# Pair products: loads moved to ScalarE's queue, one block of the split moved to VectorE, fields loaded eight pairs ahead

**Trace summary.** How to read it: one execution, slowest core, us unless ns; L and a number is a source line. 1 busy time by engine, 2 the same in 40 slices (tenths; PEclk the granted TensorE clock), 3 DMA queues, 4 the chain that set the end, 5 groups by cost and what they waited for, 6 DMA issues and landing times.

```text
span 853.9 us, 8981 instructions
## 1 busy us (share of the span) xinstructions
PE 793.1 (93%) x3312; PEld 607.3 (71%) x3312; DVE 632.6 (74%) x279; ACT 137.1 (16%) x377; POOL 250.7 (29%) x380
## 2 busy tenths in 40 slices
PE   5989899899999999999999999998998989979994
PEld 3766677667677776777777677776776767767772
DVE  1767686778787787878878787887877867867884
ACT  3321120110120111120200112101111110110111
POOL 6653323331323313131231313113113132131123
PEclk9999999999999999999999999999999999999998
DMA  8899999999999999999999999999999999999998
GB/s 332 330 425 398 397 373 390 411 391 391 406 384 424 398 418 394 414 394 423 394 398 395 413 408 395 427 395 405 407 370 373 397 389 369 401 362 343 423 426 372
DMA packets 54476, 336.40 MB, mean 394 GB/s; under 512 B 6049, under 2 KB 6049, under 8 KB 15905
## 3 DMA queue, kind: packets, MB, share of 16 engines
q1 hardware_dynamic: 54432, 335.83, 99.0%
HBM read 46.40 MB, written 289.41 MB: 393 GB/s over the span
## 4 chain that ended last, share of the span: by engine, by line
PE 72%; POOL 9%; issue 8%; DMA 6%; DVE 2%; ACT 1%; SPq 1%; DVEq 0%; POOLq 0%; ACTq 0%
PE prod_ps L232 25%; PE prod_ps L233 23%; PE prod_ps L234 23%; POOL x_lo L200 8%; DMA out_dram<-page 4%; DMA page<-x_dram 2%; DVE page L294 2%; POOL w_lo L192 1%; ACT w_hi L245 0%; SPq L142 0%; ACT x_hi L258 0%; DVE page L298 0%; SPq L155 0%; DVEq L105 0%; SPq L149 0%
## 5 line engine op out<-in xcount | busy, mean ns | idle before, releaser
L294 DVE TENSOR_TENSOR page<-prod_ps,page 128x2048 f32<-128x2048 f32 x275 | 630.3, 2292 | 211.3 <-PE prod_ps L234 191.7
L232 PE MATMUL prod_ps<-x_hi,w_hi 128*128 128x512 f32 x1104 | 450.1, 408 | 49.6 <-POOL x_lo L200 27.9
L233 PE MATMUL prod_ps<-x_lo,w_hi 128*128 128x512 f32 x1104 | 435.4, 394 | 0.0
L234 PE MATMUL prod_ps<-x_hi,w_lo 128*128 128x512 f32 x1104 | 434.7, 394 | 0.0
L232 PEld LDWEIGHTS prod_ps<-x_hi,w_hi 128*128 128x128 f32 x1104 | 208.7, 189 | 154.8 <-issue 60.7
L192 POOL TENSOR_TENSOR w_lo<-w_sb,w_hi 128x128 fp32r<-128x128 f32 x276 | 127.1, 461 | 513.1 <-ACT w_hi L245 510.4
L234 PEld LDWEIGHTS prod_ps<-x_hi,w_lo 128*128 128x128 f32 x1104 | 209.5, 190 | 47.1
L233 PEld LDWEIGHTS prod_ps<-x_lo,w_hi 128*128 128x128 f32 x1104 | 209.4, 190 | 33.0
L245 ACT CAST w_hi<-w_sb 128x128 fp32r<-128x128 f32 x276 | 82.4, 299 | 622.4 <-PE prod_ps L234 621.8
L200 POOL TENSOR_TENSOR x_lo<-page,x_hi 128x512 fp32r<-128x512 f32 x100 | 126.2, 1283 | 77.6 <-ACT x_hi L258 68.8
L258 ACT CAST x_hi<-page 128x512 fp32r<-128x512 f32 x100 | 58.6, 618 | 78.9 <-DMA page<-x_dram 70.2
## 6 DMA issues: line engine op xcount, KB each, us to landing
out_dram<-page SPq DMA_DIRECT2D x275, 1024.0 KB, 6.2
page<-x_dram SPq DMA_DIRECT2D x26, 1024.0 KB, 9.4
w_sb<-w_dram SPq DMA_DIRECT2D x69, 256.0 KB, 6.3
page<-x_dram SPq DMA_DIRECT2D x4, 256.0 KB, 4.5
out_dram<-page SPq DMA_DIRECT2D x4, 256.0 KB, 8.5
```

What stands on the lines that cost most here:

```text
L232: nc.tensor.matmul(prods[:, cols(b)], hi[:], x_hi[g % X_SLOTS][:], start=True, stop=False)
L233: nc.tensor.matmul(prods[:, cols(b)], hi[:], x_lo[g % X_SLOTS][:], start=False, stop=False)
L234: nc.tensor.matmul(prods[:, cols(b)], lo[:], x_hi[g % X_SLOTS][:], start=False, stop=True).then_inc(prod_ready, 1)
L294: nc.vector.tensor_tensor(page[k][:], prod_ps[q % 2][:], src[:], ALU.mult).then_inc(piece_done, 1)
```

**Old kernel.**

| | kernel before |
|---|---|
| median of three runs | 856.33 us |
| the profiled execution | 855.74 us, span 853.9 us |
| TensorE matmul busy | 793.1 us (93%) |
| VectorE busy | 632.6 us (74%) |
| GpSimd busy | 250.7 us (29%) |
| ScalarE busy | 137.1 us (16%) |
| HBM read / written | 46.40 MB / 289.41 MB, 393 GB/s over the span |
| q1's packets, share of 16 DMA engines | 99.0% |
| store of a page (1024 KB), median from issue to landing | 6.2 us |
| load of a page (1024 KB), median from issue to landing | 9.4 us |

**Task.**

```python
# r_x: (2048, 24, 128), W: (276, 128, 128)
pairs = np.array(list(itertools.combinations(range(24), 2)))
pi, pj = pairs[:, 0], pairs[:, 1]
xi = x[:, pi, :]
xj = x[:, pj, :]
p = jnp.einsum('bpe,pef->bpf', xi, W) * xj     # (2048, 276, 128)
```

**Modification.** Three things change. All loads behind the first ones (fields and weight chunks) are issued by ScalarE, in its own program order, with the waits for free pages there; SyncE issues the first loads and all stores. The low part of block 2 of every row's field is made by VectorE, ahead of the product of the row's last pair, instead of by GpSimd; TensorE waits for it on a semaphore of its own. A row's field is loaded eight pairs ahead of the row instead of five, which also puts the field of one more row among the very first loads.

```diff
--- before.py
+++ after.py
@@ -12,7 +12,10 @@
 W_CHUNK = 4
 W_SLOTS = 4
 SPLIT_SLOTS = 3
-X_AHEAD = 5
+
+POOL_BLOCKS = (0, 1, 3)
+DVE_BLOCK = 2
+X_AHEAD = 8
 
 
 class Plan:
@@ -56,7 +59,7 @@
         self.page_stores = []
         stores = [0] * PAGES
         gone, freed = {}, {}
-        self.load_after, self.piece_after = {}, []
+        self.load_after, self.load_freed, self.piece_after = {}, {}, []
         for q in range(n):
             if q:
                 page = self.piece_page[q - 1]
@@ -68,6 +71,7 @@
                 page = free.pop(0)
                 self.field_page[f, nth] = page
                 self.load_after[f, nth] = stores[page]
+                self.load_freed[f, nth] = freed.pop(page, 0)
                 if f < STREAMED and nth == 1:
                     at = self.first[[i for i, _ in rows].index(f)]
                 else:
@@ -124,6 +128,7 @@
         w_split = sem("w_split")
         x_hi_ready = sem("x_hi_ready")
         x_split = sem("x_split")
+        x_split_dve = sem("x_split_dve")
         prod_ready = sem("prod_ready")
         piece_done = sem("piece_done")
         page_sent = [sem(f"page_sent{k}") for k in range(PAGES)]
@@ -137,16 +142,11 @@
         @block.sync
         def _(sp):
             def load_w(c):
-                if c >= W_SLOTS:
-                    sp.wait_ge(w_split, W_CHUNK * (c - W_SLOTS + 1))
                 sp.dma_start(w_sb[c % W_SLOTS][:], w[:, c * W_CHUNK:(c + 1) * W_CHUNK, :]).then_inc(
                     w_loaded[c % W_SLOTS], 16)
 
             def load_x(f, nth):
-                k = plan.field_page[f, nth]
-                if plan.load_after[f, nth]:
-                    sp.wait_ge(page_sent[k], 16 * plan.load_after[f, nth])
-                sp.dma_start(page[k][:], x[f]).then_inc(x_loaded[f], 16)
+                sp.dma_start(page[plan.field_page[f, nth]][:], x[f]).then_inc(x_loaded[f], 16)
 
 
             first = plan.rows[0][0]
@@ -162,12 +162,6 @@
                 load_w(c)
 
             for q in range(PAIRS):
-                if q:
-                    for f, nth in plan.loads[q]:
-                        load_x(f, nth)
-                c = q // W_CHUNK + W_SLOTS - 1
-                if q % W_CHUNK == 1 and W_SLOTS <= c < CHUNKS:
-                    load_w(c)
                 k = plan.piece_page[q]
                 if q < PAIRS - 1:
                     sp.wait_ge(piece_done, q + 1)
@@ -203,7 +197,7 @@
             split_x(0, 0)
             for q in range(SPLIT_SLOTS - 1):
                 split_w(q)
-            for b in range(1, NB):
+            for b in POOL_BLOCKS[1:]:
                 split_x(0, b)
             for q in range(PAIRS):
                 if q + SPLIT_SLOTS - 1 < PAIRS:
@@ -228,7 +222,10 @@
                 for b in range(NB):
                     g = NB * r + b
                     if q == plan.first[r]:
-                        pe.wait_ge(x_split, g + 1)
+                        if b == DVE_BLOCK:
+                            pe.wait_ge(x_split_dve, r + 1)
+                        else:
+                            pe.wait_ge(x_split, len(POOL_BLOCKS) * r + POOL_BLOCKS.index(b) + 1)
                     nc.tensor.matmul(prods[:, cols(b)], hi[:], x_hi[g % X_SLOTS][:], start=True, stop=False)
                     nc.tensor.matmul(prods[:, cols(b)], hi[:], x_lo[g % X_SLOTS][:], start=False, stop=False)
                     nc.tensor.matmul(prods[:, cols(b)], lo[:], x_hi[g % X_SLOTS][:],
@@ -236,6 +233,20 @@
 
         @block.scalar
         def _(act):
+            def load_w(c):
+                act.wait_ge(w_split, W_CHUNK * (c - W_SLOTS + 1))
+                act.dma_start(w_sb[c % W_SLOTS][:], w[:, c * W_CHUNK:(c + 1) * W_CHUNK, :]).then_inc(
+                    w_loaded[c % W_SLOTS], 16)
+
+            def load_x(f, nth):
+                k = plan.field_page[f, nth]
+                if plan.load_after[f, nth]:
+                    act.wait_ge(page_sent[k], 16 * plan.load_after[f, nth])
+                if plan.load_freed[f, nth]:
+
+                    act.wait_ge(piece_done, plan.load_freed[f, nth])
+                act.dma_start(page[k][:], x[f]).then_inc(x_loaded[f], 16)
+
             def round_w(q):
                 c = q // W_CHUNK
                 if q % W_CHUNK == 0:
@@ -265,6 +276,12 @@
             for q in range(PAIRS):
                 if q + SPLIT_SLOTS - 1 < PAIRS:
                     round_w(q + SPLIT_SLOTS - 1)
+                if q:
+                    for f, nth in plan.loads[q]:
+                        load_x(f, nth)
+                c = q // W_CHUNK + W_SLOTS - 1
+                if q % W_CHUNK == 1 and W_SLOTS <= c < CHUNKS:
+                    load_w(c)
                 r = plan.row_of[q]
                 if r + 1 < ROWS:
                     early = max(plan.first[r], plan.last[r] - 1)
@@ -276,9 +293,20 @@
 
         @block.vector
         def _(dve):
+            def split_x(r, b):
+                g = NB * r + b
+                k = plan.field_page[plan.row_load(r)]
+                dve.wait_ge(x_hi_ready, g + 1)
+                nc.vector.tensor_tensor(x_lo[g % X_SLOTS][:], page[k][:, cols(b)],
+                                        x_hi[g % X_SLOTS][:].bitcast(f32), ALU.subtract).then_inc(x_split_dve, 1)
+
+            split_x(0, DVE_BLOCK)
 
             landed = {(plan.rows[0][0], 1)}
             for q in range(PAIRS):
+                r = plan.row_of[q]
+                if r + 1 < ROWS and q == plan.last[r]:
+                    split_x(r + 1, DVE_BLOCK)
                 f, nth = plan.field_load(q)
                 k, src = plan.piece_page[q], page[plan.field_page[f, nth]]
                 if (f, nth) not in landed:
```

**Forecast.** The prediction took TensorE to set the pace in the middle of the run, idle mostly waiting for x's low part at row switches. It summed 856 - 22 + 4 = 838 us, within 826 to 851.

**After the run.** The edit saved 2.5% of the run time.

The changed kernel takes 836.02 us (median of 4 runs, 833.61 to 838.44) against 857.44 us for the kernel before on the same chip: a ratio of 0.975, with a 95% interval of 0.9711 to 0.9788. Its profiled execution has a span of 834.8 us.

What follows compares the result with a forecast made beforehand.

Steps and rivals of the forecast that it cites:

- 4 us come back late in the run: Late in the run: scarce pages, a 1 MB load competing with stores, and ScalarE's issuing cost 4 us back.
- taking block 2 off GpSimd's chain of three blocks: At a row's switch: block 2 moves to VectorE, block 3 comes 1283 ns earlier; 22 of 27.9 us of waits removed.
- Loads issued sooner: Before a row's switch: loads issued sooner let block 0 be ready a pair earlier; no size of its own.
- 0.68 us for a block: VectorE's time for block 2, 25 times, some 17 us in all, fitting its idle time; delays each row's last product slightly.
- the rival named in the forecast: DMA engines already full; time won lengthens the store queue, scarce pages return it in three longer waits: about 860 us; slower 0.08.

**Why the time was right and its reason wrong.**

The forecast was 838 us within 826 to 851, and 836.02 us were measured. Its argument: when a new row of pairs begins, GpSimd makes the low part of three blocks in turn, TensorE waits for them, and moving one block to VectorE removes 22 of those 27.9 us; 4 us come back late in the run. The time was right; the cause that the forecast gave for it was wrong, and a second error hid the size of the first gain.

**The main cause.** The gain comes from issuing the later loads on ScalarE's queue instead of SyncE's. With nothing changed but the queue from which the later loads are issued, the kernel took 836.29 us, ratio 0.9751 (0.9729 to 0.9774) to the kernel before, the same as the whole change at 0.975. Before, a load was issued behind the store of the pair before and landed 9.4 us later, when the old row was nearly done. At the switch to the row that begins with pair 78 ScalarE waited 3.43 us for the field and GpSimd sat idle for 3.59 us; then four blocks at 1.3 us each had to pass through GpSimd while TensorE waited for one after the other. Issued by ScalarE, behind the end of the matmuls of the pair before, a load doesn't wait for that pair's product (2.29 us) and store, and it doesn't stand in the line of stores: with the queue alone fields land in 10.6 us where stores take 14.5 (median, 107 to 340 us). ScalarE's waits for fields fall from 70.2 to 34.4 us in 22 waits each, some 1.6 us a switch, and TensorE's wait for x's low part falls from 27.9 to 10.1 us.

**Step that failed: taking block 2 off GpSimd's chain of three blocks is the gain.** VectorE's part alone gave 857.91 us, ratio 1.0022 (0.9991 to 1.0052), and the kernel without VectorE's part, but with the loads' queue and lead, took 834.75 us. The forecast read the wait of TensorE for GpSimd (27.9 us) as the price of GpSimd's 1283 ns for a block, and did not ask what GpSimd had been waiting for. That stood in the same group of the profile: GpSimd was idle for 68.8 us before x's low part, ended by ScalarE's high part, and ScalarE for 70.2 us by the landing of fields. In the changed kernel ScalarE's wait for fields is 8.4 us:

```profile
ACT x_hi L269 <- PE prod_ps L231: 12.3, 23, 3.0
ACT x_hi L269 <- DMA page<-x_dram: 8.4, 4, 4.1
```

The last waiter and its direct releaser are one link; the cause was two links further back. Loads issued sooner were in the forecast only as a way to have block 0 ready earlier.

**What VectorE's part is worth.** Once fields land in time, it is worth something, but not at the end: the kernel with the queue and the lead but without it starts the product of pair 105 4.7 us later than the changed kernel, and is level at pair 190 (570.9 and 570.5 us). Its price was also undersized: 0.68 us for a block was estimated from a product of 512 columns, 995 ns were measured in the changed kernel. GpSimd's blocks went from 1283 to 1409 ns beside it.

**The eight pairs.** The lead (a field loaded eight pairs ahead of its row instead of five) is not needed beside the queue: with five pairs the kernel took 833.55 us. By itself, with all loads left in SyncE's queue, it brought some of the gain, 849.57 us, ratio 0.989 (0.9855 to 0.9925). In the shared queue the time from issue to landing of a field rose from 9.4 to 16.5 us as stores backed up, which used up most of the lead.

**Terms that were mis-sized: what is won early and what comes back.** The forecast took 22 us off and put 4 us back. In the profiled executions, by the start of each pair's product, the lead over the kernel before is 26.7 us at pair 105 and 14.5 us at the last pair, so 12.2 us were given back; behind the last product 4.6 us return, and the spans differ by 19.1 us. In net, 26.7 us were won and 7.6 us given back, where the forecast had 22 and 4: errors of 4.7 and 3.6 us that nearly cancel. That the sum met the time is luck.

It also came back elsewhere than the forecast had it, which put it late in the run. VectorE's waits for pages whose stores hadn't landed rose from 19.6 to 40.4 us, all of it ahead of 590 us. Changed kernel and kernel before, first from 0 to 590 us, then behind it:

```profile
DVE page L322 <- DMA out_dram<-page: 25.0, 22, 2.9
DVE page L294 <- DMA out_dram<-page: 4.0, 2, 3.8
...
DVE page L322 <- DMA out_dram<-page: 15.3, 7, 4.0
DVE page L294 <- DMA out_dram<-page: 15.7, 8, 5.3
```

That these are the stores is shown by a kernel that stores only half of each page and so leaves out half of the output: the part behind pair 105 then takes 481.1 instead of 513.4 us, and the run 803.98 us. So the rival named in the forecast, that time won lengthens the queue of stores and scarce pages return it, was real and had taken nearly half of the early gain by the last product, in many short waits (29 of VectorE's where it had 10) and not in three longer ones. It did not take all of it, because the DMA engines were not yet at their limit: from 80 to 340 us they moved 399 GB/s before and 422 GB/s after, at a share of 1.00 and 1.01.

The early stretch now asks for a little more than that. A pair stores 1 MB and loads 64 KB of weights; the 60 pairs from 45 to 105, with five fields of 1 MB on top, were worked off in 168.4 us, which asks for 428 GB/s, and the engines moved 421 in that time. So the stores form a line: from 120 to 300 us a store takes 17.4 us to land (median), where in the kernel before it took 6.5 us. First the kernel before, then the changed one:

```profile
out_dram<-page SPq DMA_DIRECT2D x59, 1024.0 KB, 6.5
...
out_dram<-page SPq DMA_DIRECT2D x65, 1024.0 KB, 17.4
page<-x_dram ACTq DMA_DIRECT2D x6, 1024.0 KB, 10.5
w_sb<-w_dram ACTq DMA_DIRECT2D x17, 256.0 KB, 8.3
```

As long as many pages are free, the line of stores costs nearly nothing: TensorE is idle for 2.0 of 260 us up to 340 us. By the kernel's plan of pages, a page is written again seven pairs after its last product from pair 112 on, five from pair 145 and three before each late switch; there the line turns into waits until it is short again (a store takes 20.2 us from 314 to 340 us, 7.3 us from 500 to 550 us). The four kernels of this study that store all pages and issue the later loads from ScalarE (the changed one, without VectorE's part, with five pairs, and with the queue alone) lead by 19.4 to 26.7 us at pair 105, but only by 15.0 to 17.5 us at pair 190.

A standstill also costs clock. After TensorE had waited 3.23 us for VectorE, up to 615.6 us of the changed kernel, its granted clock from 615 to 620 us was 0.50 of full speed, which is the lower of its two levels (1.2 of 2.4 GHz), and its matmuls came 0.43 us apart instead of 0.23. From 590 to 800 us the mean granted clock was 0.98 before, 0.97 in the changed kernel and 0.99 with half the stores.

**What stays open.** From 590 to 800 us the engines move only 388 GB/s, though stores are waited for. With three or four pages fewer transfers can be under way, which fits, but no run changed the number of pages alone. How the 2.5% of the queue divides between the sooner issue and not standing in line was not separated either. Eight pairs ahead in the shared queue, which issues far sooner still, gains only 1.1%; that suggests that the line counts for much of it, but doesn't show how much.

**What to carry to other kernels.**

Follow a wait back until nothing earlier was waiting: if the engine that releases the last wait was itself idle, its speed is not the price. Loads that others wait for and stores that nobody waits for at once should not share one queue when stores can back up. And read a gain in one stage together with the buffer that absorbs it: here the early lead of 26.7 us filled a line of stores, and when pages ran short it shrank to 14.5 us by the last product.

**What was unexpected of the hardware.**

A queue behaves as one line, for loads as for stores: with everything in one queue and fields loaded eight pairs ahead, stores, fields and weight chunks all took 16.1 to 16.5 us to land (107 to 340 us), though a weight chunk is a quarter of the size. With two queues the loads took 10.6 and 7.9 us past stores of 14.5 us. The page "DMA: Bandwidth & Descriptors" of the Trainium skill says, under "Issuing engines are not separate DMA queues", that issuing from several engines only saves the issuing sequencer's time; here the measurement differs: beside a line of stores, fields landed in 10.6 us from a queue of their own and in 16.5 us from the stores' queue, and the move to ScalarE's queue alone was worth 2.5%. The same page says under "Queues, rings and completion order" that each DMA engine takes turns between the queues that have work; the landing times agree with that.

A DMA share of 1.01 in the profile is not yet the limit: 398 to 422 GB/s all went with a share of 1.00 or 1.01.

VectorE's subtraction from two SBUF operands and GpSimd's got in each other's way. The timeline of the changed kernel at one switch (start, duration):

```profile
199.90 3.01 POOL L194 TENSOR_TENSOR x_lo<-page,x_hi 128x512 fp32r<-128x512 f32 x2 [0.57 <-ACT x_hi L269]
200.77 0.97 DVE L300 TENSOR_TENSOR x_lo<-page,x_hi 128x512 fp32r<-128x512 f32 x1
```

Over the run the subtraction took 717 to 1210 ns on VectorE, and up to 1734 ns on GpSimd, where 1314 ns was the longest before. The products of VectorE, with one operand in PSUM, kept their 2.29 us. The Trainium skill, in "SBUF — State Buffer" under "SBUF: two separate sides", says that an operation of VectorE with two SBUF inputs and one of GpSimd that reads SBUF lock each other out of a shared pair of ports; these times fit that, though no run here tells a lock from a shared rate.
